# Plain float32 products in place of three split passes, with the k and v convolution made transposed

**Profile.** The page is one execution under the profiler, slowest core; times in us unless marked ns, Lnnn a source line. Parts: engine busy times, 40 slices in busy tenths (PEclk is TensorE's granted clock), DMA queues, the critical chain, the costliest instruction groups (busy, mean ns, idle before and its releaser), DMA issues. The chain is left out here.

```text
span 5513.5 us, 91121 instructions
## 1 busy us (share of the span) xinstructions
PE 5308.2 (96%) x27988; PEld 4246.5 (77%) x27988; DVE 3090.8 (56%) x5653; ACT 2073.4 (38%) x3718; POOL 2236.9 (41%) x1832
## 2 busy tenths in 40 slices
PE   7999999999998999999999999999999989999998
PEld 5887888888887787887887878878888766666666
DVE  5554544544545444454454544544445468888887
ACT  4445544544542222222222222222222235545454
POOL 2212212211312444444444444444444436666666
PEclk9999999999999999999999999999999999999999
DMA  5545555555543444434434344344443456776764
GB/s 227 224 201 218 224 213 213 216 226 213 212 201 138 132 124 120 133 116 129 128 114 134 121 127 128 115 131 126 122 129 118 123 197 256 267 273 259 276 259 191
DMA packets 390192, 975.19 MB, mean 177 GB/s; under 512 B 20288, under 2 KB 283296, under 8 KB 361376
## 3 DMA queue, kind: packets, MB, share of 16 engines
q1 hardware_dynamic: 318720, 905.93, 45.6%
q10 hardware_dynamic: 71424, 68.66, 3.9%
HBM read 542.94 MB, written 431.58 MB: 177 GB/s over the span
## 5 line engine op out<-in xcount | busy, mean ns | idle before, releaser
L711 POOL TENSOR_TENSOR grid_lo<-grid_in,grid_hi 128x578 fp32r<-128x578 f32 x768 | 1021.5, 1330 | 1496.7 <-DVE grid_hi L746 1496.7
L895 PE MATMUL ps_conv<-grid_hi,band_hi 128*128 128x512 f32 x3072 | 1294.0, 421 | 17.9 <-POOL grid_lo L711 17.9
L895 PE MATMUL ps_conv<-grid_lo,band_hi 128*128 128x512 f32 x3072 | 1259.2, 410 | 0.0
L895 PE MATMUL ps_conv<-grid_hi,band_lo 128*128 128x512 f32 x3072 | 1253.7, 408 | 0.0
L423 POOL TENSOR_TENSOR xl<-xraw,xh 128x1024 fp32r<-128x1024 f32 x120 | 346.7, 2948 | 1219.6 <-ACT xh L374 1219.6
L832 ACT ACTIVATE kv_agg<-ps_conv 128x512 f32<-128x512 f32 x512 | 306.7, 599 | 1315.5 <-PE ps_conv L895 1315.5
L895 PEld LDWEIGHTS ps_conv<-grid_lo,band_hi 128*128 128x128 f32 x3072 | 582.3, 190 | 171.5
L895 PEld LDWEIGHTS ps_conv<-grid_hi,band_hi 128*128 128x128 f32 x3072 | 583.2, 190 | 159.3 <-issue 18.0
L895 PEld LDWEIGHTS ps_conv<-grid_hi,band_lo 128*128 128x128 f32 x3072 | 585.7, 191 | 143.3
L531 PE MATMUL ps_qkv<-xh,wq_hi 128*128 128x512 f32 x1536 | 613.5, 399 | 81.8 <-ACT stage_v L389 61.7
L531 PE MATMUL ps_qkv<-xl,wq_hi 128*128 128x512 f32 x1536 | 603.6, 393 | 0.0
(11 more groups left out here) (122 smaller groups left out, 9300.0 us busy)
## 6 DMA issues: line engine op xcount, KB each, us to landing
grid_in<-grid SPq DMA_DIRECT2D x384, 578.0 KB, 4.0
q_raw<-relu_q SPq DMA_DIRECT2D x80, 1024.0 KB, 9.4
grid<-stage_q SPq DMA_DIRECT2D x32, 2312.0 KB, 6.9
grid<-stage_k SPq DMA_DIRECT2D x32, 2312.0 KB, 6.9
grid<-stage_v SPq DMA_DIRECT2D x32, 2312.0 KB, 7.0
xraw<-in_x SPq DMA_DIRECT2D x32, 2048.0 KB, 10.5
relu_q<-qbuf SPq DMA_DIRECT2D x32, 2048.0 KB, 11.1
relu_q<-q_agg ACTq DMA_DIRECT2D x256, 256.0 KB, 2.4
```

Source lines behind the costliest of these rows:

```text
L711: nc.gpsimd.tensor_tensor(gl[s % RING][:].rearrange("p b y x -> p (b y x)"), xin[c % RING][:, 2 * half:2 * half + 2].rearrange("p b y x -> ...
L895: last = nc.tensor.matmul(ps_c[s % RING][:], w, mv, start=(k == 0), stop=(k == 11))
```

**Old kernel.**

| of the profiled execution | value |
|---|---|
| its own time | 5,515.23 us |
| its span | 5,513.5 us, mean granted TensorE clock 0.993 |
| TensorE products | 5,308.2 us (96%), 27,988 instructions |
| VectorE / ScalarE / GpSimd | 3,090.8 / 2,073.4 / 2,236.9 us |
| DMA | 975.19 MB, 177 GB/s over the span |
| stretch 60 to 1,600 us: TensorE, VectorE, ScalarE, GpSimd | 1,464.37 / 743.98 / 777.16 / 340.11 of 1,540 us; DMA busy 0.52 |
| stretch 1,700 to 4,300 us: the same | 2,581.93 / 1,273.96 / 678.39 / 1,138.61 of 2,600 us; DMA busy 0.41 |
| GpSimd `grid_lo` (128x578, two inputs) | 768 of 1,330 ns |
| four plain transposes of 128x128 in the second stage | 0.36 us from the first to the next product |
| VectorE in the output stage: reciprocal / product with `ps_rec` / adding x | 64 of 3,348 ns / 512 of 688 ns / 256 of 1,077 ns |

**Reference program.**

```python
qkv = einsum('bchw,oc->bohw', x, w_qkv)                      # 768 channels
dw  = depthwise 5x5 convolution of qkv, padding 2
agg = einsum('bgihw,goi->bgohw', dw in 96 groups of 8, w_pw) # 8x8 per group
t   = concat([qkv, agg]) as 64 heads of 24 channels
q, k, v = relu(t[:8]), relu(t[8:16]), t[16:] with a row of ones
vk  = einsum('bhen,bhdn->bhed', v, k)
out = einsum('bhed,bhdn->bhen', vk, q)
out = out[:-1] / (out[-1:] + 1e-15)
y   = batchnorm(einsum('bchw,oc->bohw', out, w_proj))
return x + y
```

**Modification.** All split operands go, and with them the casts to float32r, the subtractions that made low parts, and GpSimd's work on them. Every product is one plain float32 matmul. In the first stage x is kept as loaded, in two buffers, and read by TensorE through a view whose innermost step is four elements; k and v get a stage buffer for each half of the channels, q's relu is taken from PSUM, units of transposes and sums are spread between the banks instead of standing behind them. [...] The whole head's grid has its own six buffers. A column of ones beside v gives the sum of k. In the third stage the products are in place, the reciprocal goes into one of two buffers, and GpSimd has nothing to do.

```diff
-            for w, mv in split_passes(ws[0], ws[1], xs[0], xs[1]):
-                last = nc.tensor.matmul(ps_qkv[n % 2][:], w, mv, start=(k == 0), stop=(k == PARTS * KT - 1))
+        def x_view(par, kt, bank):
+            v = keep["x"][par][:, kt, :].rearrange("p (by yo bx xo) -> p yo xo by bx", yo=PATCH, by=NB, bx=NB)
+            return v[:, bank // 2, 2 * (bank % 2):2 * (bank % 2) + 2]
...
+                    for kt in range(KT):
+                        last = nc.tensor.matmul(ps_qkv[n % RB][:], keep["wq"][:, kt, col * P:(col + 1) * P],
+                                                x_view(par, kt, bank), start=(kt == 0), stop=(kt == KT - 1))
...
-                        nc.tensor.matmul(ps_vk[half][:, 0:2 * P + 2], kh[:, slot(half, u), t], v, ...)
-                        last = nc.tensor.matmul(ps_vk[half][:, P:2 * P + 2], kl[:, slot(half, u), t], v[:, P:], ...)
+                        last = nc.tensor.matmul(ps_vk[half][:, 0:P + 1], kT[r][:, t], vT[r][:, t, 0:P + 1], ...)
...
+                        for i, j in enumerate(ORDER):
+                            for bank in range(NBK):
+                                one_bank(b, par, half, j, bank, first)
+                                if j == 0:
+                                    for u in units_after(bank):
+                                        unit(b, half, u, first)
+                                elif half or not first:
+                                    for u in units_after(NBK * (i + 1) + bank):
+                                        unit(pb, ph, u, False)
...
+        def both_shifts(s):
+            v = pair_of(s).rearrange("p b y x -> p (b y) x")[:, :, 0:NB]
+            return bass.AP(tensor=v.tensor, offset=v.offset, ap=[list(v.ap[0]), [1, 2], [GS, 2 * GS], [1, NB]])
...
+                    nc.gpsimd.tensor_copy(gs[pair % RG][:], both_shifts(NPAIR + pair)).then_inc(s_gv, 1)
...
+                    nc.scalar.activation(gs[pair % RG][:], both_shifts(pair), ACT.Copy).then_inc(s_gk, 1)
...
-                            for w, mv in split_passes(ws[0], ws[1], xs[0], xs[1]):
-                                last = nc.tensor.matmul(ps_c[s % RING][:], w, mv, start=(k == 0), stop=(k == 11))
+                    for g in range(4):
+                        y0 = g // 2 * GS + g % 2 * (NB // 2)
+                        for k in range(4):
+                            a, b = k // 2, k % 2
+                            x = gs[s % RG][:, b].rearrange("p y x -> p (y x)")[:, (y0 + a) * NB:(y0 + a) * NB + P]
+                            last = nc.tensor.matmul(ps_c[s % RC][:, g * P:(g + 1) * P], x,
+                                                    band[s // NPAIR][:, k].rearrange("p o y x -> p (o y x)"),
+                                                    start=(k == 0), stop=(k == 3))
...
+                def conv_q(h, s):
+                        last = nc.tensor.matmul(ps_c[s % RC][:], band[2][:, k].rearrange("p o y x -> p (o y x)"),
+                                                pair_of(s)[:, :, a:a + NB, b:b + NB], start=(k == 0), stop=(k == 3))
...
-                            for i, (w, mv) in enumerate(split_passes(ws[0], ws[1], nh[c % 2][:, t], nl[c % 2][:, t])):
-                                last = nc.tensor.matmul(ps_y[kt][:], w, mv, ...)
+                            last = nc.tensor.matmul(ps_y[kt][:], mt[par][:, t, kt * P:(kt + 1) * P], ring[:, c, t],
+                                                    start=(t == 0), stop=(t == T - 1))
```

More of the change, by code:

```diff
@@ L255, in phase1_qkv @@
 def phase1_qkv(nc, keep, x_d, grid_d, q_d, n_batch):
-    TILES = PARTS * KT
     NBK = NPIX // BANK
-    NT = TILES * NBK
+    NT = 2 * PARTS * NBK
     UNITS = STG // (2 * P)
-    assert (KT * UNITS) % 4 == 0 and STG - UNITS * 2 * P <= GS
+    assert UNITS % 2 == 0 and STG - UNITS * 2 * P <= GS
+    ORDER = (1, 2, 0)
+    RB = 4
     with ExitStack() as ctx:
         m = Mem(nc, ctx)
[L269 to L272, removed]
+        stage = {(j, half): m.sb(f"stage_{'qkv'[j]}{half}", [P, NPL, GS, GS]) for j in (1, 2) for half in range(KT)}
+        stage[0, 0] = stage[0, 1] = m.sb("stage_q", [P, NPL, GS, GS])
         qbuf = m.sb("qbuf", [P, NPL, PLANE])
[L274 to L280, removed]
+        kT = [m.sb(f"kt{i}", [P, 2, P]) for i in range(2)]
+        vT = [m.sb(f"vt{i}", [P, 2, P + 2]) for i in range(2)]
+        vk_m = m.sb("vk_m", [P, DIM, HT])
+        ps_qkv = [m.ps(f"ps_qkv{i}") for i in range(RB)]
+        ps_t = [m.ps(f"ps_t{i}") for i in range(2)]
         ps_vk = [m.ps(f"ps_vk{i}") for i in range(KT)]
@@ L312, in shifted, with first_bank, staged, stage_free @@
             y0, x0 = int(yo >= 2), int(xo >= 2)
-            return stage[j][:, yi * PATCH + xi:yi * PATCH + xi + 2, y0:y0 + NB, x0:x0 + NB]
+            return stage[j, half][:, yi * PATCH + xi:yi * PATCH + xi + 2, y0:y0 + NB, x0:x0 + NB]
         def planes(ap):
             return ap.rearrange("p (a b c) -> p a b c", b=NB, c=NB)
[L318 to L333, removed]
+        def first_bank(half, j):
+            return (half * PARTS + ORDER.index(j)) * NBK
+        def staged(eng, b, half, j):
+            n = first_bank(half, j) + NBK - 2
+            for odd in range(2):
+                eng.wait_ge(s_ev[odd], b * (NT // 2) + n // 2 + 3)
+        def stage_free(eng, b, half, j):
+            if j == 0:
+                eng.wait_ge(s_st[j, half], (b * KT + half) * 16 + 16)
+                eng.wait_ge(s_qst, (b * KT + half) * 16 + 16)
+            else:
+                eng.wait_ge(s_st[j, half], b * 16 + 16)
+                eng.wait_ge(s_tp, (b * KT + half) * UNITS + UNITS)
+        def units_after(pos, *parity):
+            return [u for u in range(UNITS) if 1 + u + u // 3 - u // 12 == pos and u % 2 in (parity or (0, 1))]
+        def by_batch(eng, body):
+            body(0, 0, True)
+            with eng.Fori(0, (n_batch - 2) // 2) as i:
+                body(i * 2 + 1, 1, False)
+                body(i * 2 + 2, 0, False)
+            body(n_batch - 1, 1, False)
         with nc.Block() as block:
@@ L337, in _ @@
             def _(sp):
[L338 to L351, removed]
@@ L353, in _, with stores @@
-                for j in range(PARTS):
-                    sp.sem_inc(s_st[j], 16)
-                sp.sem_inc(s_qst, 16)
[L356 to L365, removed]
+                def stores(b, grid, q):
+                    for half in range(KT):
+                        for j in ORDER:
+                            staged(sp, b, half, j)
+                            row = (j * KT + half) * P
+                            sp.dma_start(grid[row:row + P, :],
+                                         stage[j, half][:].rearrange("p a b c -> p (a b c)")).then_inc(s_st[j, half], 16)
+                        sp.dma_start(q[half * P:(half + 1) * P, :],
+                                     qbuf[:].rearrange("p a b -> p (a b)")).then_inc(s_qst, 16)
@@ new lines, in every_second @@
+                def every_second(ap, first):
+                    return ap[first:first + n_batch - 3:2]
+                for j in (1, 2):
+                    for half in range(KT):
+                        sp.sem_inc(s_st[j, half], 16)
+                sp.sem_inc(s_st[0, 0], 16)
+                sp.sem_inc(s_qst, 16)
+                load_x(nc, keep, sp, x_d, 1, 1)
+                stores(0, grid_d[0], q_d[0])
+                with sp.Fori(0, (n_batch - 2) // 2) as i:
+                    for par in (1, 0):
+                        b = i * 2 + 2 - par
+                        sp.wait_ge(s_mm, b * NT)
+                        load_x(nc, keep, sp, every_second(x_d, 3 - par), i, 1 - par)
+                        stores(b, every_second(grid_d, 2 - par)[i], every_second(q_d, 2 - par)[i])
@@ L366, in _ @@
+                stores(n_batch - 1, grid_d[n_batch - 1], q_d[n_batch - 1])
+                for j in (1, 2):
+                    for half in range(KT):
+                        sp.wait_ge(s_st[j, half], 16 * (n_batch + 1))
+                sp.wait_ge(s_st[0, 0], 16 * (KT * n_batch + 1))
                 sp.wait_ge(s_qst, 16 * (KT * n_batch + 1))
@@ L369, in _ @@
             def _(act):
[L370 to L408, removed]
@@ L410, in _, with evict @@
-                act.sem_inc(s_ev[0], 1)
-                for yo in range(PATCH):
-                    split_hi(0, yo)
-                with act.Fori(0, n_batch - 1) as b:
-                    body(b, False)
-                body(n_batch - 1, True)
+                def evict(b, half, j, bank):
+                    n = first_bank(half, j) + bank
+                    if bank == 0:
+                        stage_free(act, b, half, j)
+                    act.wait_ge(s_mm, b * NT + n + 1)
+                    src = ps_qkv[n % RB][:]
+                    if j == 0:
+                        nc.scalar.activation(qbuf[:, 2 * bank:2 * bank + 2].rearrange("p a b -> p (a b)"), src, ACT.Relu)
```

(240 more changed lines are left out.)

566 lines of the change are left out of this document (192 added, 374 removed).

**Outcome.** Run time went up by 36.1%.

The changed kernel takes 7,515.6 us (four runs, 7,515.32 to 7,516.34) against 5,520.39 us: 1.3615 times as long, 95% interval 1.3591 to 1.3638. It is slower by 1,995 us. The granted clock is 0.997, so TensorE ran at the higher of its two levels (2.4 GHz) nearly throughout, as before (0.993).

A forecast was written before the change was run, and what follows sets the result against it. The prediction took TensorE to bound the projection and convolution stages and VectorE the output stage; 50 + 1,712 (projection) + 20 + 1,790 (convolution) + 960 (output) = 4,530 us, range 3,850 to 4,800.

The forecast's parts named there:

- the price of a plain product: All stages: one plain float32 product of 512 columns takes 0.46 us, two passes of columns, against 0.68 for three split passes.
- The convolution stage: Second stage: 256 products at 0.14 us, 32 at 0.47, 32 at 0.14; 56 us per head, 1,790 us for 32 heads.
- The output stage: Third stage: TensorE needs some 41 us per image; VectorE keeps 55 of 58 and sets the pace, 890 us plus 70.
- The step of x: Projection: x read with a 16-byte step doubles a product to 0.87 us; 107 us per image, 1,712 in all, no gain.
- The rival that came closest: Projection: each of two passes rereads x at halved rate, 188 us per image, total 5,830 us; slower overall had chance 0.15.
- GpSimd's copies: Convolution stage: GpSimd's eight copies per head hide behind TensorE's 56 us of products.

**Why the prediction was wrong.**

The forecast was 4,530 us, the measured time 7,515.6 us, on the other side of 5,520. The main cause: one plain float32 product takes TensorE about as long as four passes over its columns where the split took three, and in the first stage each of these passes took twice as long, because x was read with a step of 16 bytes. With x read in consecutive elements alone, the kernel took 6,087.4 us: 1,429 of the 2,001 us by which the profiled span grew are the step. The rest is the price of plain products, net of what the change saved: 179 us in the first stage, 212 in the second, 181 in the third. In the first stage a run shows it: still with consecutive elements, three float32r passes in place of each plain product brought 6,087.4 down to 5,842.5 us. In the other two stages it is read from the timelines below.

**The step that failed: the price of a plain product.** The prediction took the 1.85 us of the denominators in the output stage, divided them by sixteen "plain products", four side by side, and so got 0.46 us for one and "two passes of columns". Sixteen is the number of records. The program makes eight denominator products there: two chunks by four tiles; by the same division one product is 0.93 us. Each plain product is two records, and it took 0.86 us for 512 consecutive columns against 0.68 for three split passes. The count could be read before the change: its trace has 1,024 records of the denominators, and the program makes 16 x 4 x 8 = 512 products; it has 64 records of the sums over planes for 32 products. A record of 0.15 us with 144 columns was misread in the same way; its product costs twice that. The Trainium skill ("FP8 and Floating Point Precision", TensorE Precision Notes) gives true float32 four passes through the array; the trace agrees (0.86 us against 0.23 for one pass), and the prediction set the page aside on a miscount. The trace shows records and their times, not the passes within a record.

**The convolution stage.** The forecast was 56 us per head, 1,790 in all; measured were 2,944.9 us, where it had been 2,733.1. The changed kernel makes the convolution of k and v with the grid as the stationary operand, so that the result comes out transposed, and ScalarE and GpSimd copy each pair of planes for it; one pair of images then takes 16 products, and the forecast priced each at 0.14 us. The timeline of TensorE shows 32 records in 3.57 us, 0.22 us a product:

```profile
3565.62 3.74 PE L796 MATMUL ps_conv<-band,shifted 128*128 128x128 f32 x32
3569.19 1.06 PE L819 MATMUL ps_vkb<-vt_agg,kt_agg 128*128 128x129 f32 x8
```

Before the change, twelve split passes and four transposes of one pair had taken 3.41 us, from one group of transposes to the next:

```profile
2003.26 0.60 PE L904 MATMUL ps_tr<-ident,kv_agg 128*128 128x128 f32 x4
...
2006.67 0.60 PE L904 MATMUL ps_tr<-ident,kv_agg 128*128 128x128 f32 x4
```

So the transposes were saved, but the plain products cost more than the three passes and the transposes together: 0.16 us for each of 512 pairs, some 82 us. The larger part is the convolution of q, which had no transposes to save. Four plain products of 512 columns take 3.45 us after, where twelve passes took 2.95 before; over 256 pairs that makes 128 us. One such pair after:

```profile
3399.82 3.60 PE L808 MATMUL ps_conv<-grid_in,band 128*128 128x512 f32 x8
3403.27 1.05 PE L819 MATMUL ps_vkb<-vt_agg,kt_agg 128*128 128x129 f32 x8
```

And before, the first pass of one round of twelve and the first of the next:

```profile
3000.33 0.41 PE L895 MATMUL ps_conv<-grid_hi,band_hi 128*128 128x512 f32 x1
...
3003.28 0.41 PE L895 MATMUL ps_conv<-grid_hi,band_hi 128*128 128x512 f32 x1
```

Together, some 210 us, they account for the 212 us by which the second stage is slower.

**The output stage.** The forecast was that TensorE needs 41 us per image and VectorE sets the pace. Measured, TensorE stayed the limit, 99% of the stretch. Eight projection products take 7.06 us where 24 passes took 5.66, and the spreading of the reciprocal 1.07 us where two split passes took 0.67. Timeline of TensorE before the change, from the first of these passes to what follows them:

```profile
4991.19 0.50 PE L1332 MATMUL ps_y<-q_norm_hi,mt_hi 128*128 128x512 f32 x1
...
4996.85 0.51 PE L1315 MATMUL ps_rec<-rec_hi,spread 32*128 32x512 f32 x4
```

That is 1.8 us for each of 128 chunks, 230 us; TensorE's idle time in the stage fell from 70 to 25 us, and the stage is 181 us slower. VectorE's saved work could give back no more than that idle time.

**The step of x: its ratio right, its multiplier wrong.** The prediction inferred from ScalarE, whose reads at this step took 2.06 us for 1,024 elements against 2.00 for 2,048 consecutive ones, that TensorE's product would rise to 0.87 us. One record did take 0.895 us; but a product is two of them, 1.79 us. The transposes and sums, whose sums are plain products too, took 33 us per image (36 units of 0.91 us) where the forecast had 23. So the first stage came to 206 us per image ((3,334.8 - 33.8) / 16) and not 107. The Trainium skill ("Advanced Engine Details and Errata", SBUF Cachelines) says that reads need at least two hits on each 16-byte line to run at full rate; the trace agrees: 0.43 us a record with four elements of each 16 bytes, 0.45 with two, 0.895 with one.

**The rival that came closest** was the forecast's own way to slower, 5,830 us: each of two passes reads x anew at the halved rate, 1.72 us a product. The projection's product did cost 1.79 us, but the nearness is luck. The rival stands for two passes at 0.86 us; with three float32r passes over every fourth element the kernel took 6,883.7 us, 0.47 us a pass, so the 1.79 us are the time of about four passes. Most of the 1,686 us by which its total missed lies in the second stage (1,135 us) and the third (274), which it still priced by the miscounted product; the rest is the first stage's (206 us per image against its 188).

**What held.** GpSimd's copies hide behind TensorE: 256 of them at 1,094 ns, 280 us in a stage of 2,945 us, and no product waited for one.

**What to carry to other kernels.**

Before a product's price is taken from a trace, divide the records by the products that the program makes: a plain float32 product was two records here, and it cost 0.86 us for 512 columns, more than three float32r passes (0.68 to 0.72). When TensorE is the limit, work taken from the other engines is worth no more than TensorE's waits for them: here 3,981 us of their work went, and TensorE's idle time fell by only 126 us, so what the split cost them was nearly free. A layout that the split makes in passing (here x in plane order) has to be made by somebody, or every pass over it pays: one element from each 16 bytes doubled TensorE's time per column (0.895 us a record against 0.43).

**What the runs showed of the hardware that was not expected.**

- A plain float32 product shows as two records: 0.43 us each for 512 consecutive columns, 0.11 us for 128. Each record takes nearly the time of two float32r passes (0.23 to 0.24 us for 512 columns). A plain transpose is one record (1,152 for 1,152 of k); four of them in a row take 0.46 us.
- TensorE's time per column did not simply grow with the step: a step of two elements cost 5% a record (0.45 against 0.43 us), a step of four, with one element in each 16 bytes, 108% (0.895 us). Float32r passes suffer alike (0.24 to 0.47 us at a step of four). Other steps were not measured.
- GpSimd copies 1,088 elements in 1,094 ns, as quickly as ScalarE (1,108 ns), while its subtraction of 578 elements with two inputs had taken 1,330 ns.
